# Masks for four tiles by one VectorE instruction in a graph network's sums by source and by relation

**Profile.** One profiled execution on the slowest core, in us unless ns is written; L12 is line 12 of the kernel. 1 busy time (PEld: TensorE's weight loads), 2 busy tenths in 40 slices (PEclk: granted clock), 3 DMA queues, 4 the chain that ended last, 5 costly groups with the idle time before them and its releaser, 6 DMA issues. The chain is left out here.

```text
span 5236.1 us, 96694 instructions
## 1 busy us (share of the span) xinstructions
PE 3311.6 (63%) x15514; PEld 2532.8 (48%) x15515; DVE 3552.3 (68%) x11880; ACT 1459.2 (28%) x5078; POOL 3621.6 (69%) x4000
## 2 busy tenths in 40 slices
PE   0000030006777777776998998899896877777776
PEld 0000020005565656664777777777794444444443
DVE  9910892108888888886877787778687656665665
ACT  2000001000111111112777777777463111111110
POOL 4777787777777777775666666665577766666664
PEclk9999999999988888887999999999998888888888
DMA  4333335445565555554444544444323333333332
GB/s 125 99 104 101 89 103 109 116 149 161 165 166 165 166 167 164 167 166 120 143 138 136 139 138 135 136 138 122 102 89 99 113 104 97 102 97 99 96 100 73
DMA packets 505835, 654.35 MB, mean 125 GB/s; under 512 B 86320, under 2 KB 381628, under 8 KB 505278
## 3 DMA queue, kind: packets, MB, share of 16 engines
q0 software_dynamic: 150160, 395.04, 26.4%
q1 hardware_dynamic: 355247, 255.58, 17.9%
HBM read 550.22 MB, written 100.06 MB: 124 GB/s over the span
## 5 line engine op out<-in xcount | busy, mean ns | idle before, releaser
L2043 POOL DMA_INDIRECT r_row<-h_rows,r_idx x832 | 804.1, 966 | 396.6 <-PE r_p_s L2084 229.5
L1436 POOL DMA_INDIRECT a_row<-h_rows,a_idx x832 | 790.5, 950 | 411.5 <-issue 205.6
L495 POOL DMA_INDIRECT src_records<-rec,pos_slot x784 | 814.7, 1039 | 310.9 <-issue 239.2
L1022 POOL DMA_INDIRECT s_row<-h_rows,s_rec x832 | 811.5, 975 | 248.5 <-issue 227.5
L1057 PE MATMUL s_sums<-s_row,s_hotw 128*128 128x256 f32 x1664 | 617.8, 457 | 373.3 <-DVE s_hotw L1241 310.1
L2084 PE MATMUL r_p_s<-r_row,r_hot 128*128 128x272 f32 x1664 | 609.2, 479 | 315.6 <-DVE r_row L2220 307.0
L1519 PE MATMUL a_p_q<-nodes,a_hotT 128*128 x1664 | 597.4, 442 | 140.8 <-issue 79.3
L2084 PEld LDWEIGHTS r_p_s<-r_row,r_hot 128*128 128x128 f32 x1664 | 343.5, 226 | 600.1 <-DVE r_row L2220 226.2
L1057 PEld LDWEIGHTS s_sums<-s_row,s_hotw 128*128 128x128 f32 x1664 | 294.8, 217 | 491.8 <-DVE s_hotw L1241 279.6
L1249 DVE TENSOR_TENSOR nodes<-nodes,s_sums 128x385 f32 x832 | 457.2, 549 | 103.1 <-PE s_sums L1058 74.8
L1542 PE MATMUL a_p_s<-a_row,a_masked 128*128 128x257 f32 x1664 | 522.3, 397 | 1.0 <-ACT a_masked L1492 0.5
(11 more groups left out here) (312 smaller groups left out, 6744.5 us busy)
## 6 DMA issues: line engine op xcount, KB each, us to landing
s_rec<-src_records SPq DMA_DIRECT2D x832, 66.0 KB
a_locs<-dloc_rows SPq DMA_DIRECT2D x208, 256.0 KB
rec<-in_edge_attr SPq DMA_DIRECT2D x98, 448.0 KB
s_row<-h_rows,s_rec POOLq DMA_INDIRECT x832, 3.1
a_row<-h_rows,a_idx POOLq DMA_INDIRECT x832, 2.7
r_row<-h_rows,r_idx POOLq DMA_INDIRECT x832
src_records<-rec,pos_slot POOLq DMA_INDIRECT x784
h_rows<-H SPq DMA_DIRECT2D x7, 896.0 KB
```

The lines of the kernel that those rows point to most:

```text
L495: gp.indirect_dma_start(out=src_records, out_offset=bass.IndirectOffsetOnAxis(ap=pos_slot[:, k:k + 1], axis=0), in_=rec[:, k, :], in_offse ...
L1022: gp.indirect_dma_start(out=row[:, k % R, :], out_offset=None, in_=env["h0_rows"], in_offset=bass.IndirectOffsetOnAxis(ap=rec[:, k % R, DS ...
L1436: gp.indirect_dma_start(out=row[:, k, 0:D], out_offset=None, in_=env["h2_rows"], in_offset=bass.IndirectOffsetOnAxis(ap=idx[:, k:k + 1], a ...
L2043: gp.indirect_dma_start(out=row[:, k % R, 0:D], out_offset=None, in_=env["h3_rows"], in_offset=bass.IndirectOffsetOnAxis(ap=idx[:, k:k + 1 ...
```

**Starting point.**

- time, median of 3 runs: 5237.96 us (5233.02 to 5239.21)
- profiled execution: 5238.22 us, span 5236.1 us
- source stage, first to last weighted mask: 1195.1 to 2417.0 us
- relation stage, first to last mask: 4003.2 to 5198.9 us
- busy over the span: PE 63%, DVE 68%, ACT 28%, POOL 69%
- busy in 1800 to 2200 us (source stage): PE 309.07, DVE 329.06, ACT 59.30, POOL 314.31 us of 400
- busy in 4400 to 4800 us (relation stage): PE 304.05, DVE 244.53, ACT 44.09, POOL 261.14 us of 400
- granted TensorE clock in these two: 0.89 and 0.87 of full speed

**Computes.**

```python
# layers 0 and 1: rows of h gathered by dst, weighted; edge attributes; both summed by src
h = relu(layernorm(x))
x = x + segment_sum((h @ W0)[dst] * edge_weight[:, None], src) + b0
h = relu(layernorm(x))
x = x + h + z_in[in_deg] + z_out[out_deg] + cent_term + vor_term \
      + segment_sum(edge_attr @ W_sum + b_sum, src)
# (layer 2: attention over the edges)
# layer 3: rows gathered by src plus a vector of the edge's relation, summed by dst, then a GRU cell
msg = h[src] + relvectors[edge_type]
red = segment_sum(msg, dst)
x = x + gru_cell(red, h)
```

**Change tried.** In the source stage the records of four tiles count on one semaphore, and GpSimd waits for them once per four tiles. VectorE computes each edge's node number within its block for four tiles (`locate`, new), then four masks by one instruction (`hots`), then four weighted masks by one (`weigh`); both rings of masks are 16 tiles deep instead of 8, sums are added 8 positions behind instead of 4, and VectorE's work on blocks moves 4 positions later. In the relation stage VectorE makes the type masks of four tiles and then the masks of four tiles by one instruction each; the ring stays 8 deep there. TensorE waits for masks once per four tiles in both.

```diff
-    R, H = SLOT, UNROLL
-    LAG = 4
+    R, H = SLOT, SLOT
+    BLOCKS_READ = UNROLL
+    LAG = 8
-    SP_LEAD, POOL_LEAD, DVE_LEAD = 16, 5, 2
+    SP_LEAD, POOL_LEAD, DVE_LEAD = 16, 5, 6
+        local = sb(ctx, "s_local", [P, H])
-        rec_in = [sem(f"s_rec_in{k}") for k in range(R)]
+        rec_in = [sem(f"s_rec_in{k}") for k in range(R // FOUR)]
+        def four_of(k, g):
+            return g * (WOVEN // FOUR) + k // FOUR
+        def slot_in(eng, k, g):
+            eng.wait_ge(rec_in[k % R // FOUR], turn_of(k, g) * (16 * FOUR) + 16 * FOUR)
 # GpSimd, gather
-                    own_wait(gp, rec_in[k % R], turn_of(k, g) * 16 + 16)
+                    if k % FOUR == 0:
+                        slot_in(gp, k, g)
+                        gp.nop(nofuse=True)
 # TensorE, sum_rows
-                    pe.wait_ge(hotw_ready, i + 1)
+                    if k % FOUR == 0:
+                        pe.wait_ge(hotw_ready, four_of(k, g) + 1)
 # VectorE, source stage
+                def locate(i, k, opening, g):
+                    if k % FOUR:
+                        return
+                    slot_in(ve, k, g)
+                    if not opening or k >= H:
+                        ve.wait_ge(hot_ready, four_of(k, g) - (H // FOUR - 1))
+                    nc.vector.tensor_tensor(local[:, slots(k)].rearrange("p (k o) -> p k o", o=1), rec[:, slots(k), SRC:SRC + 1],
+                                            pbase[:, bass.ds(i, FOUR)].rearrange("p (k o) -> p k o", o=1), ALU.subtract
+                                            ).then_inc(local_ready, 1)
                 def hots(i, k, opening, g):
-                    ve.wait_ge(rec_in[k % R], turn_of(k, g) * 16 + 16)
+                    if k % FOUR:
+                        return
+                    ve.wait_ge(local_ready, four_of(k, g) + 1)
                     if not opening or k >= H:
-                        ve.wait_ge(summed, i - H + 1)
-                    nc.vector.tensor_scalar(hot[:, k % H, :], c["iota"][:], pbase[:, bass.ds(i, 1)], rec[:, k % R, SRC:SRC + 1],
-                                            ALU.add, ALU.is_equal).then_inc(hot_ready, 1)
+                        ve.wait_ge(summed, i - (H - FOUR))
+                    nc.vector.tensor_tensor(hot[:, slots(k), :], c["iota"].rearrange("p (a n) -> p a n", a=1).broadcast_to([P, FOUR, P]),
+                                            column(local[:, slots(k)].rearrange("p (k o) -> p k o", o=1)), ALU.is_equal
+                                            ).then_inc(hot_ready, 1)
                 def weigh(i, k, opening, g):
-                    ve.wait_ge(hot_ready, i + 1)
-                    nc.vector.tensor_scalar(hotw[:, k % H, :], hot[:, k % H, :], rec[:, k % R, WGT:WGT + 1], None,
+                    if k % FOUR:
+                        return
+                    ve.wait_ge(hot_ready, four_of(k, g) + 1)
+                    nc.vector.tensor_tensor(hotw[:, slots(k), :], hot[:, slots(k), :], column(rec[:, slots(k), WGT:WGT + 1]),
                                             ALU.mult).then_inc(hotw_ready, 1)
-                woven(ve, (LAG, add), (1, weigh), (0, hots), ...
+                woven(ve, (LAG, add), (2, weigh), (1, hots), (0, locate), ...
 # TensorE, relation stage, sum_rows
-                    pe.wait_ge(S["hot_ready"], i * 2 + 2)
+                    if k % FOUR == 0:
+                        pe.wait_ge(S["hot_ready"], (g * (WOVEN // FOUR) + k // FOUR) * 2 + 2)
 # VectorE, relation stage
                 def hots(i, k, opening, g):
+                    if k % FOUR:
+                        return
+                    if not opening or k >= R:
+                        ve.wait_ge(S["summed"], i - (R - FOUR))
+                    nc.vector.tensor_tensor(row[:, k % R:k % R + FOUR, D:DW], row_of(RELS), column(c["dtyp"], i, RELS),
+                                            ALU.is_equal).then_inc(S["hot_ready"], 1)
                     if not opening or k >= H:
-                        ve.wait_ge(S["summed"], i - H + 1)
-                    nc.vector.tensor_scalar(hot[:, k % H, :], c["iota"][:], c["dloc"][:, bass.ds(i, 1)], None,
-                                            ALU.is_equal).then_inc(S["hot_ready"], 1)
-                    if not opening or k >= R:
-                        ve.wait_ge(S["summed"], i - R + 1)
-                    nc.vector.tensor_scalar(row[:, k % R, D:DW], c["iota"][:, 0:RELS], c["dtyp"][:, bass.ds(i, 1)], None,
+                        ve.wait_ge(S["summed"], i - (H - FOUR))
+                    nc.vector.tensor_tensor(hot[:, k % H:k % H + FOUR, :], row_of(P), column(c["dloc"], i, P),
                                             ALU.is_equal).then_inc(S["hot_ready"], 1)
```

More of the change, by code:

```diff
@@ L36 @@
 UNROLL = 8
+FOUR = 4
 SLOT = 2 * UNROLL
@@ L914, in sources_and_layers_0_1 @@
         tables, based, cleared = sem("s_tables"), sem("s_based"), sem("s_cleared")
-        rec_in = [sem(f"s_rec_in{k}") for k in range(R)]
+        rec_in = [sem(f"s_rec_in{k}") for k in range(R // FOUR)]
         row_in = [sem(f"s_row_in{k}") for k in range(R)]
-        hot_ready, hotw_ready = sem("s_hot_ready"), sem("s_hotw_ready")
+        local_ready, hot_ready, hotw_ready = sem("s_local_ready"), sem("s_hot_ready"), sem("s_hotw_ready")
         summed, block_added = sem("s_summed"), sem("s_added")
@@ L971, in load_records @@
                         sp.wait_ge(summed, i - R + 1)
-                    sp.dma_start(rec[:, k % R, :], env["src_records"][bass.ds(firsts[k % 4], P), :]).then_inc(rec_in[k % R], 16)
+                    sp.dma_start(rec[:, k % R, :], env["src_records"][bass.ds(firsts[k % 4], P), :]).then_inc(rec_in[k % R // FOUR], 16)
                 def load_weights():
@@ L1226, in load_blocks, with slots @@
                 def load_blocks(i, k):
-                    if k % H == 0:
+                    if k % BLOCKS_READ == 0:
                         _, blocks[:] = nc.values_load_multi_w_load_instructions(
-                            blk[0:1, bass.ds(i + (PAD - LAG), H)], engines=(DVE_E,), min_val=0, max_val=BLOCKS - 1,
+                            blk[0:1, bass.ds(i + (PAD - LAG), BLOCKS_READ)], engines=(DVE_E,), min_val=0, max_val=BLOCKS - 1,
                             skip_runtime_bounds_check_because=BLOCK_RANGE)
+                def slots(k):
+                    return slice(k % R, k % R + FOUR)
@@ new lines, in column @@
+                def column(t):
+                    return t.broadcast_to([P, FOUR, P])
+                def locate(i, k, opening, g):
[7 more added lines that the diff above has]
+                                            ).then_inc(local_ready, 1)
@@ L1242, in weigh @@
+                    ve.wait_ge(hot_ready, four_of(k, g) + 1)
+                    nc.vector.tensor_tensor(hotw[:, slots(k), :], hot[:, slots(k), :], column(rec[:, slots(k), WGT:WGT + 1]),
                                             ALU.mult).then_inc(hotw_ready, 1)
                 def add(i, k, opening, g):
-                    b = blocks[(k + LAG) % H]
+                    b = blocks[(k + LAG) % BLOCKS_READ]
                     ve.wait_ge(summed, i + 1)
@@ L1339, in make_q @@
                     nc.vector.tensor_tensor(at(acc, b)[:, 0:D + 1], p_q, qkb[:], ALU.add).then_inc(S["q_ready"], 1)
-                woven(ve, (LAG, add), (1, weigh), (0, hots), once={24: [key_bias]}, begin=load_blocks,
+                woven(ve, (LAG, add), (2, weigh), (1, hots), (0, locate), once={24: [key_bias]}, begin=load_blocks,
                       nodes=[(DVE_LEAD + p, s) for p, s in (
@@ L2211, in load_blocks, with column, row_of @@
                             skip_runtime_bounds_check_because=BLOCK_RANGE)
+                def column(t, i, w):
+                    return t[:, bass.ds(i, FOUR)].rearrange("p (k o) -> p k o", o=1).broadcast_to([P, FOUR, w])
+                def row_of(w):
+                    return c["iota"][:, 0:w].rearrange("p (a n) -> p a n", a=1).broadcast_to([P, FOUR, w])
                 def hots(i, k, opening, g):
-                    if not opening or k >= H:
-                        ve.wait_ge(S["summed"], i - H + 1)
-                    nc.vector.tensor_scalar(hot[:, k % H, :], c["iota"][:], c["dloc"][:, bass.ds(i, 1)], None,
-                                            ALU.is_equal).then_inc(S["hot_ready"], 1)
-                    if not opening or k >= R:
-                        ve.wait_ge(S["summed"], i - R + 1)
-                    nc.vector.tensor_scalar(row[:, k % R, D:DW], c["iota"][:, 0:RELS], c["dtyp"][:, bass.ds(i, 1)], None,
+                    if k % FOUR:
[4 more added lines that the diff above has]
+                                            ALU.is_equal).then_inc(S["hot_ready"], 1)
+                    if not opening or k >= H:
+                        ve.wait_ge(S["summed"], i - (H - FOUR))
+                    nc.vector.tensor_tensor(hot[:, k % H:k % H + FOUR, :], row_of(P), column(c["dloc"], i, P),
```

**Estimate beforehand.** The prediction took GpSimd to bound the source stage, with TensorE waiting for masks in the relation stage. It summed 5238 + 50 (lengthened gathers) - 10 (relation stage) = 5278 us, range 5222 to 5325.

**Effect.** Faster: a run takes 2.9% less time than it did.

The changed kernel took 5085.51 us (median of 8 runs, 5081.05 to 5091.57) against 5237.82 us before on the same chip: ratio 0.971, 95% interval 0.9699 to 0.972, 152 us faster.

| stage | before | after | difference | fetch packets before, after |
|---|---|---|---|---|
| source | 1225.4 us | 1252.7 us | +27.3 | 122, 18 |
| attention (not touched by the diff) | 1184.4 us | 1055.1 us | -129.3 | 127, 8 |
| relation | 1200.4 us | 1143.4 us | -57.0 | 117, 10 |

The account below looks back on a forecast made before the run.

Parts of the forecast that it names:

- GpSimd sets the pace in the source stage, and a lighter VectorE, deeper rings and waits by fours buy nothing there: Source stage: GpSimd's gathers and powers fill all 700 us of a stretch; lighter VectorE, deeper rings, waits by fours gain nothing.
- Mask instructions that read two SBUF tensors hold up gathers, +50 us: Source stage: wide VectorE masks lengthen GpSimd's gathers, 0.12 us each, two per four tiles, 208 fours: +50 us.
- In the relation stage the 7 us wait behind VectorE's jump stays: Relation stage: TensorE's worst mask wait, 7 us once per loop turn behind VectorE's candidate chain and jump, stays.
- VectorE saves 0.15 us a tile in the relation stage, -10 us in all: Relation stage: VectorE saves 0.15 us a tile, first mask 0.2 us later; some 0.3 us less per block, -10 us.
- the forecast's strongest rival: Gathers fall into step with VectorE, seldom held; TensorE's waits shorten over 0.5 us a block: 5215 us; faster 0.23.

**Why the prediction was wrong.**

The forecast was 5278 us, 40 us slower; the kernel got 152 us faster. The main cause of the measured outcome: VectorE's instructions are no longer fetched again in every turn of its loops. The step that failed: the forecast added up the source and the relation stage, put the attention stage, whose code isn't in the diff, at nothing without a word, and took VectorE's stop at each turn's jump for fixed. Those stops were repeated fetches, and the change ended them in the attention stage too: 129 us of its 152. The change made VectorE's program shorter (635 instructions fewer in the built program), so the loops of the three large stages lie elsewhere in it; before, each turn of each loop brought about five 8 KB packets of instructions, and VectorE stood for about 5 us at the jump in the attention and the relation loop. The fetch queue moved 400 packets before and 69 after. With 58 empty VectorE instructions added to the kernel before, and nothing else, the attention stage fell from 1184 to 1057 us and the relation stage from 1200 to 1127 us; that kernel took 0.960 of the time before (on a chip where the kernel before is 0.4% slower), the change 0.971. With 90 empty instructions in front of the attention loop of the changed kernel its stage went back up from 1055 to 1154 us and its fetches from 8 to 128.

Such a stop in the relation stage of the kernel before, and TensorE's wait for a mask behind it:

```profile
4538.19 0.44 DVE L2228 TENSOR_TENSOR sums<-sums,r_p_s 128x272 f32 x1 [5.31 <-issue]
...
4539.19 3.99 PE L2084 MATMUL r_p_s<-r_row,r_hot 128*128 128x272 f32 x8 [7.24 <-DVE r_row L2220]
```

- "GpSimd sets the pace in the source stage, and a lighter VectorE, deeper rings and waits by fours buy nothing there": right. After the change GpSimd's idle time there was still "issue" alone, and a kernel that kept rings, lag and waits but had narrow masks ran the stage in 1231 us, against 1225 before and 1253 to 1257 with the wide masks.
- "Mask instructions that read two SBUF tensors hold up gathers, +50 us": right in kind, mis-sized. The stage lost 27.3 us, gathers were busy for 27.2 us more. The sum had 0.12 us for each of 416 mask instructions. Held gathers were 157 of 832 and took 1173 ns, where those of the kernel before took 975 on average: 157 x 0.20 = 31 us. The other 675 took 970 ns, which gives 4 us back. At random phases about 180 would be hit (416 x 0.55 / 1.26) and lose 0.27 us each, so mostly the loss of each was too high: those that are hit catch a shorter rest of the instruction. Why was not tested; VectorE works on what the gathers bring, so its phase need not be random.
- "In the relation stage the 7 us wait behind VectorE's jump stays": this step failed. The stop at the jump was in the trace (VectorE idle 5.31 us in the rows above) and was taken for a fixed price. It was a repeated fetch that depends on where the body lies, and a change that removes instructions moves it. With it gone TensorE's longest wait for a mask is 3.4 us in the changed kernel instead of 7.6, and with the old masks the relation stage gets 74 us shorter (1200 to 1127).
- "VectorE saves 0.15 us a tile in the relation stage, -10 us in all": wrong in sign. In the kernel with 58 empty instructions added, the masks for four tiles made that stage 12 us longer (1127 to 1139): TensorE waited 188.5 us of 900 for masks instead of 133.4, each wait 0.67 us longer where the forecast had the first mask 0.2 us later, and adds now wait for each other (64.8 us).
- What the forecast left out weighed most: the attention stage. Its 129 us are most of the gain. VectorE's "issue" waits stood in that stage's trace before, 103.8 us in 21 times in 2600 to 3600 us. That the forecast's strongest rival also said "faster", by shorter waits of TensorE for masks, is no merit of it: those waits got shorter by the fetches and longer by the masks.
- The Trainium skill (Runtime: NRT & Kernel Launch, Instruction fetch mechanics) says that an engine's instructions are prefetched in sequence and that a taken branch whose target is outside the small window held on chip waits for a fetch. The waits at the jumps, 4.8 us in the attention loop, agree. It gives 16 KiB blocks of 256 instructions, two of them; here the packets of the queue that the effect shows in have 8 KB (those of the other instruction queue, 28 before, have 16 KB), some 128 instructions of VectorE lie between fetches, and bodies that by the count lie in three such pieces were not fetched again.

**What to carry to other kernels.**

Look at the "instruction" queues and at once-per-turn idle time under "issue" before judging a change: ending the repeated fetches of two loops was worth 209 us here, more than the edit itself, and any edit ahead of it may start or end that, in stages that the edit doesn't touch. To compare two versions of a kernel with long loop bodies, pad both until neither refetches; here the change is 1.1% slower than the kernel before once both are placed well (0.971 against 0.960, each against the kernel before on its own chip). Where GpSimd's gathers set the pace, long VectorE instructions with two SBUF inputs cost gather time, even if they save VectorE time.

**What the runs showed of the hardware.**

- A VectorE loop body of 314 instructions cost 1184, 1154 or 1055 us for the same 832 tiles, by its place alone. Four pieces of 128 instructions touched: about 5 packets of 8 KB a turn; three: none. Where the pieces' borders lie was fitted: counted in the traces, repeated turns left out, any place from 62 to 79 past a multiple of 128 fits the loops of the three stages in all six kernels, four pieces where they are fetched again and at most three where not. Two shifts planned with such a fit (58 and 90) did what it said, and the fetches outside the loops agree: 115 of 303 stand at 60 to 70 past a multiple of 128, where an even spread would put 26.
- In the attention stage TensorE's granted clock went with these stalls: 0.94 with them, 1.00 without, 0.96 in the changed kernel with 90 empty instructions, at the same matmuls per tile. In the relation stage it did not: 0.87 with them, 0.85 without (old masks in both). How much of the attention stage's time is the clock and how much the stall was not separated; the stalls alone add up to 118.8 us of 129 there, and to 107.4 us of 99 in the kernel with 90 empty instructions.
- The same refetch cost nothing in the source stage, 122 packets or 22 (1225 and 1229 us), where GpSimd's gathers set the pace: GpSimd's idle time there is nearly all "issue" in both, 0.28 and 0.29 us a gather.
- A gather is lengthened by a wide VectorE instruction with two SBUF inputs that runs 0.13 us after the gather's start (1173 ns on average, up to 1487), and not by an add of 0.55 us that reads PSUM at that moment (957 ns). A second SBUF input is not needed for it: in the attention stage of the kernel before, 21 gathers with a TENSOR_SCALAR of 512 elements that reads one SBUF tensor and a column of one number per partition (`a_hotT`) running at that moment took 1034 ns on average, up to 1209, against 945 ns with nothing running.
